# Copies, a reciprocal and a convolution tap moved to ScalarE, and the last four scan units of mamba moved to the next loop body

## The chip, the cores and the metric

The kernel runs on one core of one Trainium2 chip. Its time is the device time of one execution in microseconds. Before the change three runs gave 7035.72, 7050.86 and 7061.73 us, median 7050.86. A core has TensorE (PE, matmuls and transposes, results in PSUM banks), VectorE (DVE), ScalarE (ACT), GpSimd (POOL) and SyncE (SP, which issues the DMAs here). Each engine works through its own instructions in order; they wait for one another on semaphores.

## The reference

Six layers follow one another on x (32 batches of 256 tokens, 256 features), each in the form x = layernorm(x + layer(x)):

```
x = LN(x + causal attention, 16 heads of 32)                      attn0
x = LN(x + mLSTM(q = x, k = v = ctx), 8 heads)                    mlstm
x = LN(x + gated columns: 16 columns, top 1, then LN)             ffn0
x = LN(x + mamba(x))                                              mamba
x = LN(x + masked cross-attention to ctx, 16 heads of 16)         xattn
x = LN(x + attention among the top 128 tokens by gate, 16 heads)  moe
```

Three details matter here. mLSTM divides by a normaliser: `C_norm = C / (max(|sum C|, exp(-max_log_D)) + 1e-6)`. Mamba begins with a causal depthwise convolution of 4 taps, `xc = silu(conv(xi) + b)`, and its core is a recurrence over the 256 tokens, for 512 channels with 16 states each: `h = exp(dt*A)*h + dt*B*x`, `y = sum(h*C)`, then `(y + Dp*xc)*silu(z)` and an output projection. The softmaxes of attn0, xattn and moe have their probabilities with the queries on the partitions, and these are transposed before the product with v.

## The kernel before

All is float32 except some masks and one-hot tables. One batch is 256 tokens, as two tiles of 128 partitions. The layers are cut into steps with names such as attn0_t3 or mamba_u7, and these into three stages: FIRST (attn0, mlstm, ffn0), SECOND (mamba), THIRD (xattn, moe). A loop body works on three batches at once: FIRST of batch b, SECOND of b-1, THIRD of b-2. There are a first body with FIRST alone, one with FIRST and SECOND, 30 bodies with all three (`Fori(2, NB)`), one with SECOND and THIRD, and one with THIRD. Between bodies all engines drain, SyncE clears the semaphores (L382) and lets the next body begin ("turn").

Within a body every engine runs through one list, ORDER (L99), written out by hand or by a planner, and does its own part of each step. So an instruction stands behind all of the earlier steps on its engine. PSUM results go through a ring of 7 banks in the order of the steps (`Ring`, FILLS); PAIRED names results which need two neighbouring banks, WITH names a result whose bank is freed with another's. An eighth bank, ybank, holds the sums of mamba.

The steps that the change touches:

- attn0_s / attn0_t / attn0_o: scores of two heads into two banks, their maxima on VectorE (L1142, L1143), exponentials on ScalarE (L873, L874); attn0_t transposes the probabilities into banks aTA (512 columns) and aTB (256 columns), VectorE copies aTA (L1150) and ScalarE aTB (L834) to pT; attn0_o multiplies with v.
- xattn_s / xattn_t: likewise for four heads; maxima L1366, exponentials L1017, xTA copied by VectorE (L1374) and xTB by ScalarE (L1026), 512 columns each. moe_t has one bank, copied by VectorE (L1435).
- mlstm_o: VectorE builds the normaliser in rinv (L1195 to L1197), takes the reciprocal (L1198) and multiplies (L1199).
- mamba_x, xi, z: transposes of x3 (x3T), the projection's halves; ScalarE copies xi to xp (L834) and takes the Silu of z (L965). mamba_conv: VectorE multiplies the last tap and adds the bias for four channel tiles (L1286), then adds three more taps (L1291); ScalarE's Silu makes xc (L969). mamba_bc, dt, sp: B, C and dt, softplus (L847, L848, L978, L979), the products (L1298, L1300). SyncE stores the rows of dt and of dt*xc in DRAM (L1639) and loads them back spread over the partitions (rep, L1602), for the channel tiles ct = 0 and 1; rep(2) and rep(3) follow at mamba_u4 and mamba_u8.
- the scan: 16 units u, with 4 units to a channel tile. mamba_m makes dBx in hs (VectorE, L1310), mamba_u makes dA (four exponentials on ScalarE, L988) and scans (VectorE, L1317), mamba_c multiplies by C (VectorE, L1322), mamba_s sums over the states (TensorE, L640), and mamba_y gates after each fourth unit (L1330, L1333). dA and hs have two slots each, so m of unit u waits until the sum of unit u-2 is done.
- mamba_out (TensorE's projection from xc, L415; VectorE's addition, L1337) and mamba_ln end the stage. They are the last of ORDER but for ffn0_res.

The buffers of mamba share room: xp lies over dtR[0] and the start of dtR[1], mT and xd over dxR, and cvF and dtF are hs[0] and hs[1].

## Time and profile before

| | |
|---|---|
| profiled execution | 7055.1 us |
| its span | 7053.4 us, mean granted TensorE clock 0.834 |
| PE busy | 5565.6 us (79%) |
| DVE busy | 5248.9 us (74%) |
| ACT busy | 3563.8 us (51%) |
| POOL busy | 273.2 us (4%) |
| DMA | 318.29 MB, mean 45 GB/s |

A busy time is that in which at least one instruction of the engine ran; the share is of the span. In groups of instructions the busy time is the sum for the whole execution and the mean is of a single instruction's duration, which may overlap with that of the next. The granted clock is given as a share of full speed, so 1.00 is 2.4 GHz and 0.50 is 1.2 GHz. The chain that ended last is shared among DMA 29%, DVE 26%, PE 25%, issue 8%, ACT 7%.

### The profile page before, as it was taken

The numbers are of one execution on the slowest core, as the hardware profiler recorded it, in microseconds if no ns is written. First come the engines' busy times: TensorE is split into PE (matmuls) and PEld (weight loads), VectorE is DVE, ScalarE is ACT, GpSimd is POOL, SyncE is SP. The second block draws the span as 40 slices with busy tenths as digits, with TensorE's granted clock in tenths as the row PEclk, the third lists the DMA queues.
The fourth block names the chain that finished last, engine by engine and source line by source line (L and its number), as shares of the span: only waits on it lengthen the run. The fifth ranks groups of instructions, "written<-read, shape, count | busy, mean of one in ns | idle before, by whom it ended". The sixth has DMA issues, their size and how long they took to land.

```text
span 7053.4 us, 106774 instructions
## 1 busy us (share of the span) xinstructions
PE 5565.6 (79%) x40130; PEld 3835.2 (54%) x40130; DVE 5248.9 (74%) x8234; ACT 3563.8 (51%) x8903; POOL 273.2 (4%) x239
## 2 busy tenths in 40 slices
PE   5688787888778887778887788887788887788865
PEld 3455555555555555555555555555555555555543
DVE  2677778777778777788777787777887777877776
ACT  2455554555455555545555455555555555454543
POOL 0000000000000000000000000000000000000000
PEclk7688888888888888888888888888888888888877
DMA  1111111111101111111111111111111111111110
GB/s 59 51 52 40 48 42 43 50 47 43 48 33 50 53 42 48 41 41 50 53 37 49 38 44 53 47 43 46 38 46 53 43 49 41 39 50 53 37 49 15
DMA packets 132078, 318.29 MB, mean 45 GB/s; under 512 B 12577, under 2 KB 80313, under 8 KB 123217
## 3 DMA queue, kind: packets, MB, share of 16 engines
q1 hardware_dynamic: 131536, 310.76, 13.4%
q8 instruction: 378, 6.19, 0.4%
q14 instruction: 164, 1.34, 0.1%
HBM read 267.69 MB, written 42.99 MB: 44 GB/s over the span
## 4 chain that ended last, share of the span: by engine, by line
DMA 29%; DVE 26%; PE 25%; issue 8%; ACT 7%; SPq 3%; POOL 2%; DVEq 0%; ACTq 0%
DMA x<-in_x 18%; DMA second<-dx_rows 6%; PE bank L406 5%; DMA dx_rows<-second 4%; DVE second L1322 3%; DVE second L1310 3%; PE bank L674 3%; DVE second L1317 3%; SPq L1639 2%; DVE first L1198 2%; PE bank L446 2%; POOL first L1500 1%; PE ybank L640 1%; PE bank L481 1%; PE bank L397 1%
## 5 line engine op out<-in xcount | busy, mean ns | idle before, releaser
L1317 DVE TENSOR_TENSOR_SCAN second<-second 128x1024 f32<-128x1024 f32 x512 | 1177.5, 2321 | 2.9 <-ACT second L988 2.8
L988 ACT ACTIVATE second<-second,anew 128x255 f32<-128x255 f32 x2048 | 856.3, 501 | 60.4 <-DMA second<-dt_rows 51.4
L1310 DVE TENSOR_TENSOR second<-second 128x1024 f32<-128x1024 f32 x512 | 617.9, 1218 | 331.5 <-DMA second<-dx_rows 242.0
L1322 DVE TENSOR_TENSOR second<-second 128x1024 f32<-128x1024 f32 x512 | 628.2, 1252 | 0.0
L1017 ACT ACTIVATE third<-bank,xnm 128x256 f32<-128x256 f32 x1024 | 397.5, 478 | 289.2 <-DVE xnm L1366 288.0
L640 PE MATMUL ybank<-second,sumi 128*32 128x256 f32 x4096 | 372.4, 458 | 169.7 <-DVE second L1322 169.3
L873 ACT ACTIVATE first<-bank,nmx 128x256 f32<-128x256 f32 x512 | 245.9, 480 | 500.0 <-DVE nmx L1143 497.4
L1366 DVE TENSOR_REDUCE xnm<-bank 128x4 f32<-128x1024 f32 x256 | 309.9, 1221 | 106.9 <-PE bank L674 106.3
L397 PE MATMUL bank<-ident,x 128*128 128x128 f32 x640 | 130.2, 365 | 314.9 <-issue 218.4
L674 PE MATMUL bank<-third 32*128 32x256 f32 x2048 | 343.1, 459 | 0.0
L1286 DVE TENSOR_SCALAR second<-second,convw,convb 128x256 f32<-128x256 f32 x128 | 44.2, 409 | 370.5 <-ACT second L834 370.5
L684 PE MATMUL bank<-ident,third 128*128 128x128 f32 x2048 | 286.0, 281 | 20.4 <-ACT third L1017 20.4
L640 PEld LDWEIGHTS ybank<-second,sumi 128*32 128x32 f32 x4096 | 108.6, 121 | 348.5 <-DVE second L1322 285.1
L397 PEld LDWEIGHTS bank<-ident,x 128*128 128x128 f32 x640 | 102.5, 189 | 349.2 <-issue 255.0
L674 PEld LDWEIGHTS bank<-third 32*128 32x128 f32 x2048 | 202.3, 213 | 144.8 <-issue 125.3
L684 PEld LDWEIGHTS bank<-ident,third 128*128 128x128 f32 x2048 | 226.7, 143 | 97.8 <-issue 51.3
L406 PE MATMUL bank<-xT,first 128*128 128x256 f32 x1024 | 263.5, 422 | 0.0
L446 PE MATMUL bank<-first 32*128 32x256 f32 (+1 forms) x2048 | 261.5, 377 | 0.0
L1298 DVE TENSOR_TENSOR second<-second 128x1024 f32<-128x1024 f32 x32 | 39.2, 1225 | 297.7 <-ACT second L979 297.7
L415 PE MATMUL bank<-first 128*128 128x256 f32 x1024 | 229.6, 382 | 32.3 <-DVE first L1253 32.3
L834 ACT ACTIVATE first<-bank 128x256 f32<-128x256 f32 (+1 forms) x448 | 202.8, 477 | 102.6 <-PE bank L513 67.2
L406 PE MATMUL bank<-second,win 128*128 128x256 f32 x1024 | 254.0, 411 | 0.3 <-ACT second L834 0.3
(292 smaller groups left out, 12542.1 us busy)
## 6 DMA issues: line engine op xcount, KB each, us to landing
second<-dt_rows SPq DMA_DIRECT2D x128, 512.0 KB
second<-dx_rows SPq DMA_DIRECT2D x128, 512.0 KB
first<-in_wproj SPq DMA_DIRECT2D x32, 1024.0 KB, 4.9
first<-in_wcols SPq DMA_DIRECT2D x32, 1024.0 KB, 4.8
second<-bc_rows SPq DMA_DIRECT2D x256, 128.0 KB, 3.0
dt_rows<-second SPq DMA_DIRECT2D x128, 128.0 KB
dx_rows<-second SPq DMA_DIRECT2D x128, 128.0 KB
x<-in_x SPq DMA_DIRECT2D x33, 256.0 KB, 2.8
```

The source lines that it names most:

```text
L397: last = pe.transpose(bk[:, d * T + t * P:d * T + t * P + P], src[:, t, d * P:d * P + P], ident[:, :])
L406: last = mm(bk[:, m * n:(m + 1) * n], w[:, k, (m0 + m) * P:(m0 + m + 1) * P], src[:, k, 0:n], start=(k == 0), stop=(k == kt - 1))
L446: last = mm(bk[:, c:c + (qt + 1) * P], qT[o:o + 32, j, qt * P:(qt + 1) * P], kT[o:o + 32, j, 0:(qt + 1) * P], start=False, stop=(qt == 0), ...
L640: last = mm(ybank[32 * g:32 * g + 32, 0:T], sumi[:, :], hs[u % 2][:, g, :], start=(ng == 0), stop=(ng == NP - 1))
L674: last = mm(bk[:, m * T:(m + 1) * T], xqm[o:o + 32, m, j, qt * P:(qt + 1) * P], xkT[o:o + 32, j, :], start=False, stop=(m == 1), skip_grou ...
L684: last = pe.transpose(bk[:, m * P:(m + 1) * P], xpr[:, u % 2, m * T + k * P:m * T + (k + 1) * P], ident[:, :])
L988: last = A(dA[u % 2][:, g, 1:T], dtR[ct % 2][:, g, 1:T], ACT.Exp, scale=anew[:, 4 * ct + g, ng:ng + 1])
L1017: last = A(xpr[:, u % 2, (m0 + m) * T:(m0 + m + 1) * T], bk[:, m * T:(m + 1) * T], ACT.Exp, bias=xnm[:, u % 2, m0 + m:m0 + m + 1])
L1310: TTn(hs[u % 2], dxR[ct % 2], brep[:, ng, :].unsqueeze(1).to_broadcast([P, 4, T]), ALU.mult).then_inc(sig("dBx_ready"), 1)
L1317: dve.tensor_tensor_scan(flat, dA[u % 2].rearrange("p g t -> p (g t)"), flat, 0.0, ALU.mult, ALU.add).then_inc(sig("scanned"), 1)
L1322: TTn(hs[u % 2], hs[u % 2], crep[:, u % NP, :].unsqueeze(1).to_broadcast([P, 4, T]), ALU.mult).then_inc(sig("hc_ready"), 1)
L1366: dve.tensor_reduce(xnm[:, u % 2, :], pair.rearrange("p b (m k) -> p (b m) k", m=2), AX.X, ALU.max, negate=True).then_inc(sig("xattn_max"), 1)
```

## The change

Work moved from VectorE to ScalarE: the copies of aTA, xTA and moe's transposes (aTA and aTB, and xTA and xTB, become neighbouring banks, and one ScalarE copy takes both); in mlstm_o the addition of 1e-6 and the reciprocal become exp(-ln(r + 1e-6)), with a signal each way; in the convolution the last tap with the bias becomes two activations per bank ahead of xi's copy. attn0's six transposes are spread over both banks, three and three.

The stages are cut anew (CUT = 12): SECOND ends after unit 11 and y2, and units 12 to 15, y3, mamba_out and mamba_ln open THIRD, so one body later. In that body they stand ahead of the next batch's mamba steps in each buffer's use, and waits are added: mamba_x on ScalarE waits for the four dBx, mamba_xi for the four dA and sums, mamba_z for y3's gating, mamba_conv for mamba_out's matmuls. rep(2) and rep(3) are issued at mamba_y0 and mamba_y1, and the turn waits for the loads. ORDER is written anew.

```diff
+CUT = 12
+def units(a, b):
+    return [s for u in range(a, b + 2) for s in
+            ([f"mamba_s{u - 2}"] if u - 2 >= a else []) + ([f"mamba_m{u}"] if u < b else [])
+            + ([f"mamba_c{u - 1}"] if a <= u - 1 < b else []) + ([f"mamba_u{u}"] if u < b else [])
+            + ([f"mamba_y{(u - 2) // NP}"] if u - 2 >= a and (u - 2) % NP == NP - 1 else [])]
+SECOND = (["mamba_x", "mamba_xi", "mamba_z", "mamba_conv", "mamba_bc", "mamba_dt", "mamba_sp"] + units(0, CUT))
+THIRD = (units(CUT, NU) + ["mamba_out", "mamba_ln", "xattn_c", "xattn_x", "xattn_kv", "xattn_q", "xattn_s0"]
...
-PAIRED = ("aSA", "mKA", "xSA", "fSA")
-WITH = {"mKB": "mKA"}
+PAIRED = ("aSA", "aTA", "mKA", "xSA", "xTA", "fSA")
+WITH = {"aTB": "aTA", "mKB": "mKA", "xTB": "xTA"}
 ORDER = """
+    mamba_m12 attn0_x mamba_m13 mamba_u12 mamba_u13 mamba_c12 mamba_c13 mamba_m14 mamba_m15 mamba_u14 mamba_u15
+    mamba_x attn0_q mamba_c14 mamba_c15 attn0_k mamba_s12 mamba_s13 attn0_v mamba_xi mamba_y3 attn0_s0 mamba_s14
+    mamba_s15 attn0_s1 mamba_z mamba_conv mamba_out mamba_ln xattn_c mamba_bc attn0_t0 mamba_dt attn0_s2 mamba_sp
+    xattn_x attn0_t1 mlstm_c xattn_kv attn0_t2 attn0_s3 attn0_s4 xattn_q attn0_o0 attn0_t3 attn0_t4 attn0_s5
+    attn0_s6 xattn_s0 xattn_s1 attn0_s7 mamba_m0 mamba_m1 attn0_t5 mamba_u0 mamba_c0 attn0_t6 attn0_t7 attn0_o1
+    mamba_u1 xattn_t0 attn0_o2 attn0_o3 xattn_t1 mamba_s0 xattn_s2 xattn_s3 mamba_m2 mamba_c1 attn0_out mamba_u2
+    xattn_t2 xattn_t3 attn0_ln xattn_s4 xattn_s5 mlstm_x mamba_s1 mamba_c2 mamba_m3 mamba_m4 mamba_u3 xattn_o0
+    mamba_s2 mamba_c3 mamba_u4 xattn_t4 xattn_t5 xattn_s6 xattn_s7 mamba_c4 mlstm_gates mamba_m5 mamba_y0
+    mlstm_scans mamba_u5 mamba_s3 mamba_s4 xattn_t6 xattn_t7 mamba_m6 mamba_c5 mlstm_acol mlstm_ebc mamba_u6
+    mlstm_p0 mamba_m7 mlstm_p1 mamba_u7 mamba_s5 mlstm_p2 mlstm_p3 mlstm_o0 mlstm_o1 mamba_c6 xattn_o1 mlstm_mean
+    mamba_c7 xattn_out mlstm_var mlstm_hn xattn_ln mlstm_ln moe_gate ffn0_x mamba_s6 mamba_s7 mamba_m8 mamba_m9
+    moe_rank mamba_u8 mamba_u9 ffn0_in ffn0_c0 ffn0_c1 ffn0_c2 ffn0_c3 ffn0_gate mamba_c8 moe_pick ffn0_top moe_qkv
+    moe_s0 moe_s1 moe_s2 moe_t0 mamba_y1 moe_s3 mamba_s8 mamba_c9 moe_t1 ffn0_m0 ffn0_m1 ffn0_m2 mamba_m10 ffn0_m3
+    mamba_s9 moe_t2 moe_t3 mamba_m11 mamba_u10 mamba_c10 mamba_u11 moe_o0 moe_o1 mamba_c11 ffn0_out moe_out moe_y
+    mamba_s10 moe_ln ffn0_ln mamba_y2 ffn0_res mamba_s11
...
 ScalarE, attn0_t:
-                            copy_out(f"aTB{p}", pT[:, p % 4, 512:768])
+                            pair = ring.both(act, f"aTA{p}", f"aTB{p}")
+                            A(pT[:, p % 4, :].rearrange("p (h n) -> p h n", h=2), pair[:, :, 0:384], ACT.Copy)\
+                                .then_inc(ring.free(f"aTA{p}"), 1)
 ScalarE, mlstm_o:
+                            act.wait_ge(sig("norm_ready"), j + 1)
+                            link(A(r, r, ACT.Ln, bias=epsc[:, 1:2]))
+                            A(r, r, ACT.Exp, scale=-1.0).then_inc(sig("norm_inverse"), 1)
 ScalarE, mamba_x, xi, z, conv:
+                                act.wait_ge(sig("dBx_ready"), rest(steps))
...
+                                act.wait_ge(sig("dA_ready"), rest(steps))
+                                act.wait_ge(sig("y_summed"), rest(steps))
                             for i in range(2):
+                                bk = ring.made(act, f"xi{i}")
+                                for ct in (2 * i, 2 * i + 1):
+                                    A(cvF[:, ct, :], bk[:, ct % 2 * T:(ct % 2 + 1) * T], ACT.Identity,
+                                      scale=W["convw"][:, ct, KC - 1:KC], bias=W["convb"][:, ct:ct + 1])
                                 copy_out(f"xi{i}", xp[:, 2 * i:2 * i + 2, KC - 1:])
...
+                                act.wait_ge(sig("yb_ready"), rest(steps) // NP)
...
+                                ring.made(act, "y3")
 VectorE, mlstm_o:
-                            link(TTn(r, bk[:, T:2 * T], r, ALU.max))
-                            link(TS(r, r, 1e-6, None, ALU.add))
-                            link(dve.reciprocal(r, r))
+                            TTn(r, bk[:, T:2 * T], r, ALU.max).then_inc(sig("norm_ready"), 1)
+                            dve.wait_ge(sig("norm_inverse"), j + 1)
 SyncE:
-                        elif s in ("mamba_u4", "mamba_u8"):
-                            sp.wait_ge(sig("scanned"), int(s[7:]))
-                            rep(int(s[7:]) // NP + 1)
+                        elif s in ("mamba_y0", "mamba_y1"):
+                            ct = int(s[7:])
+                            sp.wait_ge(sig("scanned"), nth(steps, NP * ct) + NP)
+                            rep(ct + 2)
```

`rest(steps)` is 4 where the body holds the last four units and 0 elsewhere; `nth(steps, u)` is a unit's place within its body: units 12 to 15 come first there, as 0 to 3, and unit u below 12 as u + 4 (u in the second body).

## Rows read from the trace of the kernel before

**Rows 1.** Busy time by stretch: PE, PEld, DVE, ACT, POOL, PEclk, DMA, GB/s.

```profile
374.70:6798.80 6424.10, 5179.87 (x37621) 3576.67 (x37621) 4914.29 (x7710) 3334.35 (x8340) 247.57 (x182) 0.84 0.14 45
2733.70:2792.30 58.60, 52.16 (x278) 39.55 (x278) 24.03 (x44) 37.26 (x81) 1.78 (x3) 0.91 0.22 67
2792.30:2948.70 156.40, 120.15 (x976) 79.27 (x976) 139.78 (x214) 73.98 (x197) 6.49 (x5) 0.81 0.11 37
```

**Rows 2.** Waits of DVE: who for whom, us in total, times, longest.

```profile
DVE second L1286 <- ACT second L834: 370.5, 32, 12.2
DVE second L1310 <- DMA second<-dx_rows: 242.0, 32, 16.6
```

**Rows 3.** Timeline, body from 2733.7: start, us, engine, line, shapes, count, idle before.

```profile
2737.33 2.79 PE L397 MATMUL bank<-ident,x 128*128 128x128 f32 x12 [7.62 <-issue]
2751.88 1.05 ACT L969 ACTIVATE second<-second 128x1024 f32<-128x1024 f32 x1
2792.27 1.23 DVE L1310 TENSOR_TENSOR second<-second 128x1024 f32<-128x1024 f32 x1 [6.78 <-DMA second<-dx_rows]
```

**Rows 4.** Groups of DVE instructions that leave it.

```profile
L1150 DVE COPY first<-bank 128x512 f32<-128x512 f32 x256 | 169.3, 682 | 6.1 <-PE bank L458 6.1
L1374 DVE COPY third<-bank 128x512 f32<-128x512 f32 x256 | 170.9, 678 | 22.8 <-PE bank L684 22.8
L1435 DVE COPY third<-bank 128x512 f32<-128x512 f32 x128 | 84.3, 678 | 12.9 <-PE bank L754 12.9
L1198 DVE RECIPROCAL first<-first 128x256 f32<-128x256 f32 x64 | 112.2, 1753 | 2.2
L1197 DVE TENSOR_SCALAR first<-first 128x256 f32<-128x256 f32 x64 | 18.8, 294 | 2.2
L1286 DVE TENSOR_SCALAR second<-second,convw,convb 128x256 f32<-128x256 f32 x128 | 44.2, 409 | 370.5 <-ACT second L834 370.5
```

**Rows 5.** Groups of ACT instructions, shapes apart.

```profile
L834 ACT ACTIVATE first<-bank 128x256 f32<-128x256 f32 x256 | 97.0, 396 | 15.1 <-PE bank L463 13.2
L1026 ACT ACTIVATE third<-bank 128x512 f32<-128x512 f32 x256 | 156.6, 614 | 18.9 <-PE bank L684 14.6
L943 ACT ACT_TABLE_LOAD x32 | 41.1, 1283 | 0.6
```

**Rows 6.** Groups of DVE instructions of scan, taps and maxima.

```profile
L1317 DVE TENSOR_TENSOR_SCAN second<-second 128x1024 f32<-128x1024 f32 x512 | 1177.5, 2321 | 2.9 <-ACT second L988 2.8
L1322 DVE TENSOR_TENSOR second<-second 128x1024 f32<-128x1024 f32 x512 | 628.2, 1252 | 0.0
L1291 DVE SCALAR_TENSOR_TENSOR second<-second,convw 128x256 f32<-128x256 f32 x384 | 160.6, 481 | 3.4
L1366 DVE TENSOR_REDUCE xnm<-bank 128x4 f32<-128x1024 f32 x256 | 309.9, 1221 | 106.9 <-PE bank L674 106.3 <-ACT third L1017 0.5
```

**Rows 7.** Groups of PE instructions.

```profile
L406 PE MATMUL bank<-second,win 128*128 128x256 f32 x1024 | 254.0, 411 | 0.3 <-ACT second L834 0.3
L415 PE MATMUL bank<-wout,second 128*128 128x256 f32 x512 | 171.6, 508 | 64.3 <-DVE second L1333 64.3
L640 PE MATMUL ybank<-second,sumi 128*32 128x256 f32 x4096 | 372.4, 458 | 169.7 <-DVE second L1322 169.3
L446 PE MATMUL bank<-first 32*128 32x256 f32 (+1 forms) x2048 | 261.5, 377 | 0.0
L684 PE MATMUL bank<-ident,third 128*128 128x128 f32 x2048 | 286.0, 281 | 20.4 <-ACT third L1017 20.4
```

**Rows 8.** Busy time in one stretch.

```profile
2862.00:2878.00 16.00, 12.86 (x68) 8.11 (x72) 15.09 (x29) 8.37 (x24) 0.00 (x0) 0.50 0.19 67
```

**Rows 9.** Busy time of the bodies outside the loop.

```profile
175.90:374.70 198.80, 133.86 (x791) 89.38 (x792) 133.10 (x185) 81.64 (x196) 7.18 (x7) 0.72 0.14 46
6799.00:6969.20 170.20, 94.19 (x660) 60.93 (x658) 118.16 (x153) 68.54 (x167) 1.62 (x2) 0.75 0.12 41
6969.20:7053.40 84.20, 56.24 (x464) 39.26 (x464) 33.82 (x72) 30.45 (x82) 1.26 (x1) 0.83 0.02 7
```

More of the change, by code:

```diff
@@ L115, with nth, rest @@
 """.split()
 assert sorted(ORDER) == sorted(FIRST + SECOND + THIRD)
+def nth(steps, u):
+    return u - CUT if u >= CUT else u + rest(steps)
+def rest(steps):
+    return NU - CUT if "mamba_out" in steps else 0
 def part(*stages):
```

161 lines of the change are left out of this document (65 added, 96 removed).

## The prediction

> **What bounds the kernel now.** I read the page's busy shares and slices first, then the start instructions of SyncE to cut the span into bodies, then the windows of the loop and of one body, then VectorE's waits, then the timeline of the same body. The 30 bodies of the loop take 6424.1 us, 214.1 us each; the other 629 us are the set-up, two bodies ahead and two behind [rows 1]. In each body VectorE is busy for 4914.3/30 = 163.8 us and TensorE for 172.7 us, so neither fills it. The body from 2733.7 to 2948.7 falls into two parts [rows 1]. In the first 58.6 us VectorE works 24.0 us (41%) and TensorE 52.2 (89%). In the other 156.4 us VectorE works 139.8 us (89%), TensorE 120.2 (77%) at a mean granted clock of 0.81. The border is the first product of the scan, mamba_m0, which waits for the dx rows out of DRAM. VectorE's two large waits lie ahead of it: 370.5 us in 32 times until ScalarE has copied xi, and 242.0 us in 32 times for dx_rows, 7.6 each [rows 2]. So the kernel is bound in turn by a chain (x3T, xi, convolution, bc, dt, softplus, rows to DRAM and back; 58.6 us) and by VectorE's queue. A gain must come from fewer VectorE microseconds after m0, or from VectorE work moved ahead of m0.
>
> **What the offload removes.** Per body, from the groups' busy time over 32 batches [rows 4]: attn0's copy of aTA 169.3/32 = 5.29 us, xattn's of xTA 170.9/32 = 5.34, moe's 84.3/32 = 2.63, the reciprocal 112.2/32 = 3.51, its addition of 1e-6 18.8/32 = 0.59, the convolution's last tap 44.2/32 = 1.38. Sum 18.7 us; VectorE keeps 145.1.
>
> **What it adds on ScalarE.** A copy of 256 elements is 0.40 us and one of 512 is 0.61 [rows 5]; the Silu of 1024 takes 1.05 [rows 3]. So 768 elements are about 0.83, and each attn0_t grows by 0.43, each xattn_t by 0.44: 16 of them, 7.0 us. Four moe copies at 0.61 are 2.5; two Ln and two Exp of 256 at about 0.40 each 1.6; four taps at 0.4 1.6. Sum 12.7, against 3334.4/30 = 111.1 now [rows 1]: 124, under two thirds of any body I consider. It hides beside VectorE, unless a copy queues behind exponentials. The new order also puts ffn0_c0 to c3 right behind ffn0_in, with the gate's exponentials after them: of the table loads one pair (to Exp and back to Gelu) falls away, 2 x 1.28 = 2.6 us [rows 5], which I count at nothing.
>
> The new wait: in mlstm_o VectorE now stands while ScalarE does Ln and Exp, at least 0.8 us and with the handoffs about 1.1, twice: 2.2 us idle. Queued behind it are VectorE's products of hT, moe and scan steps. If ScalarE is just then in a unit of scan exponentials (four at 0.5) it is up to 2 us more each; below, it cannot cost less than 0.8. I take 2.2.
>
> The pairing of aTA/aTB and xTA/xTB in neighbouring banks frees both at once. Its cost lies between 0 and, where the second half waited for a later bank, some 0.5 us a step on TensorE (16 steps, 8 us); nearest is the transpose group, where TensorE waited only 20.4 us in 2048 matmuls for ScalarE [rows 7]. I take 0.
>
> **What the cut of the scan moves.** Units 12 to 15 (scan 1177.5/512 = 2.30 us, c 628.2/512 = 1.23 and m, the same shape, as c: 4.76 us each [rows 6], 19.0 together), y3, mamba_out and mamba_ln (0.9 + 2.4 on VectorE, eight passes at the 0.35 to 0.48 us that 256 elements take in the taps [rows 4, 6]) go to the start of the next body, where VectorE now idles. But they stand ahead of the chain: xi on ScalarE waits for all four sums (xp, cvF lie over dtR and hs), and the convolution's Silu waits for TensorE's mamba_out, as it overwrites xc. I walk it, from the clear. A body's first matmul comes 3.6 us in [rows 3]; I give VectorE the same. m12, m13, two scans, two c: 9.5 us, to 13. m14 waits for s12 on TensorE, behind both transposes, q and k; 16 matmuls of a projection are 254.0/64 = 4.0 us [rows 7], so s12 comes at about 14. m14, m15, scans, c: 9.5 more, 23.5; s15 at 24.5. TensorE in the meantime does v and xi. y3 to 25.5; ScalarE's taps and xi copies 2.7 us, 27.5; two score maxima and three taps (160.6/32 = 5.0 us [rows 6]) on VectorE, 32.5. TensorE: attn0_s1, z (4.0), mamba_out (171.6/32 = 5.4 mixed clock, [rows 7]) end at 34 to 35. The Silu ends at 36. Now it ends at 2752.93, 19.2 us in, and m0 starts 39.3 us after it [rows 3]; 36 + 39.3 = 75.3, and attn0's t0 and s2 stand between bc and softplus on ScalarE: m0 at 76, that is 17 us later than now.
>
> SP's part moves too: rep(2) and rep(3), two DMAs each, are issued at y0 and y1 rather than u4 and u8. m8 is far behind y0, so I price this at 0; bounds: nothing, or one load latency as m0's 7.6 us each [rows 2]. Rep(3) is now a body early, so the wait of the turn for it is over long before. Nothing new is on GpSimd but waits; its copies of x3 are wanted only at mamba_out.
>
> **The sum for a body.** VectorE ahead of m0: 24.0 now, less the tap 1.4, the seven copies ordered there 4.7, two xattn maxima 2.4 (309.9/256 = 1.21 each [rows 6]), plus those of attn0_s4 to s7 at the same 1.2, 4.8, units 19.0, y3, out and ln 3.3, attn0_o0 0.4: 43.0 us. Left behind m0: 145.1 - 43.0 = 102.1. At today's 89.4% that is 114.2, with the norm's waits 116.4. TensorE's work is the same 172.5. Ahead of m0: 52.2, plus the sums 372.4/128 = 2.9, mamba_out 5.4, three more attn0 score steps at 1.5 (261.5/256 = 1.0 and the mask 0.5), one transpose step and o0 2.3, less two xattn score steps and four transpose steps (286.0/256 = 1.1 each [rows 7]), 8: 59.3. Left: 113.2. A mean clock of 0.81 over 156.4 us is 59 us at 1.2 GHz and the rest at 2.4. One such stretch, 2862 to 2878, is at 0.50 throughout and TensorE is busy in 12.9 of its 16 us [rows 8]; at that 80%, some 47 of the 120 us are worked at half rate and cost about 23 more than at the full one. The stretch began behind a gap in which TensorE waited. With VectorE's work 11% less there are fewer gaps; I take a third of the 23, 8. 105.2 at the 89% which TensorE reaches ahead of m0 is 118.2; with 1.3 for the norm's waits, in which it has nothing either, 119.5. TensorE is thus as near to the bound as VectorE (116.4), and I take the larger. Body: 76 + 119.5 = 195.5, 18.6 less; x 30 = 558 us.
>
> The Trainium skill, page "TensorE: Matmul & The Clock Gate", section "HAM oscillation", says matmuls that come in bursts between waits lose the full rate again and again. The half-rate stretch agrees [rows 8]; by that rule alone a body that stays bursty keeps its 23 us, and the sum would be some 8 us a body higher.
>
> The outer bodies [rows 9]: the first is only FIRST's chain, unchanged. The second (198.8) loses the units, out, ln, half of the copies: -28. The one before last (170.2): m0 17 later, then 79 instead of 112: -16. The last (84.2) gains units, out and ln: +29. Sum -15. So 7055.1 - 558 - 15 = 6482, and as the execution is 4 us over the median of the runs, 6480.
>
> **Rivals.**
> (B) TensorE's queue takes over behind m0 without a better clock. 113.2 us at 89% would be 127, body 203: 7055 - 11.1 x 30 - 15 = 6710. For it: TensorE's work is untouched and its share must rise from 77%. Against: what it waits for is VectorE (169.3 us for the c products, against 20.4 for ScalarE's exponentials [rows 7]).
> (C) Fewer gaps give the clock back almost whole, VectorE sets the pace at 95%: 102.1/0.95 + 2 = 110, body 186: 7055 - 28 x 30 - 15 = 6200. For it: VectorE's 89% of now already bears TensorE's half rate. Against: m0 may also be late.
> (D) Slower. TensorE behind m0 keeps its present share of 77%, since the in-order queues now alternate with ScalarE's copies as they did with VectorE's: 113.2/0.77 = 147, body 223, 7055 + 8.9 x 30 - 15 = 7310. It decides below a share of 113.2/138 = 82% at today's clock. Against: the share is what VectorE's saturation left it.
> (E) No change: m0 comes at 95, as attn0's steps ahead of it queue on TensorE at half rate, and 119.5 follow: 214.5, 7050. Nothing ahead of m0 now runs at a mean clock below 0.91 [rows 1].
>
> **How the numbers follow.** Forecast 0.56, B 0.20, C 0.15, D 0.05, E 0.04. The forecast's own range is 6380 to 6600 (3.5 us a body either way). With B and most of C the range is 6230 to 6740. A measurement of this kernel tells about 0.5% from no change. Faster: 0.56 + 0.20 + 0.15 = 0.91, plus 0.01 of E's near side 0.92; same 0.03; slower 0.05.
>
> **What would show it.** In the profile after: a loop body of 193 to 198 us; VectorE about 145 us in each; first m0 product at 72 to 80 us after the clear; mean granted clock above 0.84; ScalarE about 122; the reciprocal's place on VectorE idle about 1.1 us twice. Wrong: m0 beyond 85, or TensorE's busy time a body still 172 with a share behind m0 under 85%, or long waits of TensorE for ScalarE's copies.

## The result and the profile after

The kernel after takes 6771.28 us (median; 6759.22 to 6802.51), the kernel before 7051.32 us beside it on the same chip: a ratio of 0.9611, 95% interval 0.9574 to 0.9648. The change is worth 280 us. The forecast was 6480 us with a range of 6230 to 6740, so the sign and the order of size held, the gain was half of the one forecast, and the time lies 31 us outside the range.

First the page's busy time, and the windows of the loop and of one body of it, cut at mamba_m0's first product. The columns of a window are its ends, its length, then the busy time and count of PE, PEld, DVE, ACT and POOL, the granted clock, the DMA share and GB/s.

```profile
span 6757.4 us, 106291 instructions
PE 5423.4 (80%) x40130; PEld 3751.0 (56%) x40130; DVE 4738.2 (70%) x7338; ACT 3825.4 (57%) x9223; POOL 222.9 (3%) x239
357.00:6464.50 6107.50, 5027.78 (x37620) 3488.26 (x37620) 4438.12 (x6870) 3576.41 (x8640) 199.12 (x180) 0.84 0.14 47
2607.40:2680.40 73.00, 62.62 (x432) 45.55 (x436) 41.27 (x60) 50.74 (x115) 1.95 (x3) 0.92 0.17 53
2680.40:2812.30 131.90, 107.17 (x830) 71.49 (x821) 106.76 (x169) 68.46 (x174) 4.69 (x3) 0.77 0.12 44
```

A body of the loop takes 6107.50/30 = 203.6 us, where it took 214.1 [rows 1]. VectorE is busy 147.9 us of it, where it was 163.8; TensorE 167.6, where it was 172.7. The first part of the body is 14 us longer (it now holds the cut units), the second 24.5 us shorter. But in this second part VectorE is busy for 81% where it was for 89%, TensorE for 81% where it was for 77%, and the granted clock is 0.77 where it was 0.81 [rows 1]. Neither engine is near the bound, and TensorE lost clock. As the granted clock has two levels, a mean of 0.77 over 131.9 us is 61 us at 1.2 GHz (an estimate from the window), where it was 59 of the longer stretch before.

The bodies outside the loop, in the same columns:

```profile
35.25:173.07 137.82, 95.63 (x594) 66.08 (x594) 37.95 (x92) 46.21 (x113) 4.38 (x3) 0.78 0.06 20
173.07:357.00 183.93, 125.46 (x743) 83.59 (x744) 101.92 (x149) 79.43 (x184) 5.11 (x5) 0.73 0.16 49
6464.50:6636.20 171.70, 99.82 (x660) 64.00 (x660) 110.58 (x137) 75.37 (x175) 1.95 (x3) 0.69 0.13 41
6636.20:6757.40 121.20, 74.37 (x512) 48.77 (x512) 47.40 (x81) 43.28 (x104) 1.26 (x1) 0.74 0.02 5
```

Against [rows 9] the second body is 14.9 us shorter, the one before last 1.5 longer, the last 37.0 longer. With the set-up and the first body, which end 2.8 us earlier, all of this comes to 649.9 us, 20.6 more than before.

Where do the engines stand? These are the waits of VectorE, TensorE and ScalarE in the whole execution (who for whom, us in total, times, longest), with the groups of the moved copies:

```profile
DVE second L1338 <- issue: 375.7, 30, 13.4
DVE second L1345 <- ACT second L1022: 219.0, 87, 4.7
DVE first L1231 <- ACT first L934: 65.5, 64, 1.0
ACT second L1022 <- DMA second<-dt_rows: 171.0, 32, 13.8
PE bank L493 <- ACT first L894: 153.3, 32, 9.2
PE bank L414 <- issue: 315.1, 29, 11.1
L1060 ACT ACTIVATE third<-bank 128x1024 f32<-128x1024 f32 x256 | 252.1, 1013 | 91.1 <-PE bank L697 90.7
L894 ACT ACTIVATE first<-bank 128x768 f32<-128x768 f32 x256 | 201.3, 811 | 9.4 <-PE bank L476 7.6 <-PE bank L493 1.7
```

L1338 is the first product of a scan unit, L1345 the scan, L1022 ScalarE's exponentials for it, L894 the copy of attn0's probabilities, L1231 the multiplication behind mlstm's reciprocal, L414 a body's first transposes. The 375.7 us of L1338 are VectorE's idle time just ahead of m0. The scan waits 219.0 us for ScalarE in 87 places; before, all 512 scans had 2.9 us of idle time ahead of them [rows 6]. Some 129 us of this is scan 12 at the start of each body (4.29 us in the body read here, 30 times), so about 90 lie elsewhere. TensorE's waits in the kernel before, for comparison:

```profile
PE bank L397 <- issue: 218.4, 29, 7.8
PE bank L441 <- DVE first L1150: 116.5, 31, 12.7
```

The first is the wait for a body's first transposes, across the end of the body before. It was 7.5 us a body and is 10.9 now; in the run with the cut alone (e2 below) it is 313.0 us, with the offload alone (e1) 218.6, so it comes with the cut. The second is a wait of TensorE for VectorE's copy of the probabilities, so a wait of this kind was there before; now it is for ScalarE's copy. The timeline of one place shows how (start, us, engine, line, operation, count, idle before and what ended it):

```profile
2675.34 1.70 ACT L1022 ACTIVATE second<-second,anew 128x255 f32<-128x255 f32 x4 [4.68 <-DMA second<-dt_rows]
2676.95 1.48 ACT L894 ACTIVATE first<-bank 128x768 f32<-128x768 f32 x2
2677.88 1.51 PE L493 MATMUL bank<-first 128*32 128x256 f32 x16 [4.53 <-ACT first L894]
2680.49 2.36 DVE L1338 TENSOR_TENSOR second<-second 128x1024 f32<-128x1024 f32 x2 [12.27 <-issue]
```

The copy (L894) stands on ScalarE's queue behind exponentials that wait 4.68 us for their rows from DRAM, and TensorE stands 4.53 us for the copy. This gap lies just ahead of m0 in time, at 2680.49, and the lower clock behind it:

```profile
2670.00:2675.00 5.00, 3.34 (x46) 2.39 (x46) 0.00 (x0) 0.66 (x1) 0.00 (x0) 1.00 0.27 93
2675.00:2680.40 5.40, 2.52 (x32) 1.74 (x36) 0.00 (x0) 5.02 (x12) 0.00 (x0) 0.59 0.26 103
2688.00:2692.00 4.00, 4.00 (x15) 1.91 (x16) 2.71 (x4) 0.57 (x2) 0.00 (x0) 0.50 0.11 41
2692.00:2696.00 4.00, 4.00 (x14) 2.77 (x11) 2.44 (x3) 2.60 (x8) 0.00 (x0) 0.50 0.00 0
```

### The profile page after: what moved, and what is told of

The parts are those of the page before. It is cut to its first block and busy times, and to the rows that moved or that the text cites. A ratio compares the mean times of both kernels' runs of the same rounds, so it can differ in the third digit from the quotient of the medians.

```text
span 6757.4 us, 106291 instructions
## 1 busy us (share of the span) xinstructions
PE 5423.4 (80%) x40130; PEld 3751.0 (56%) x40130; DVE 4738.2 (70%) x7338; ACT 3825.4 (57%) x9223; POOL 222.9 (3%) x239
## 5 line engine op out<-in xcount | busy, mean ns | idle before, releaser
L1345 DVE TENSOR_TENSOR_SCAN second<-second 128x1024 f32<-128x1024 f32 x512 | 1158.9, 2279 | 219.1 <-ACT second L1022 219.0
L1022 ACT ACTIVATE second<-second,anew 128x255 f32<-128x255 f32 x2048 | 859.2, 501 | 216.9 <-DMA second<-dt_rows 171.0
L1338 DVE TENSOR_TENSOR second<-second 128x1024 f32<-128x1024 f32 x512 | 612.7, 1218 | 507.8 <-issue 375.7
L1351 DVE TENSOR_TENSOR second<-second 128x1024 f32<-128x1024 f32 x512 | 616.7, 1215 | 2.3
L652 PE MATMUL ybank<-second,sumi 128*32 128x256 f32 x4096 | 407.0, 487 | 250.4 <-DVE second L1351 130.8
L414 PE MATMUL bank<-ident,x 128*128 128x128 f32 x640 | 141.8, 375 | 452.3 <-issue 315.1
L414 PEld LDWEIGHTS bank<-ident,x 128*128 128x128 f32 x640 | 100.8, 190 | 491.4 <-issue 350.6
L1181 DVE TENSOR_REDUCE nmx<-bank 128x2 f32<-128x512 f32 x256 | 175.9, 687 | 208.7 <-PE bank L463 206.1
L1060 ACT ACTIVATE third<-bank 128x1024 f32<-128x1024 f32 x256 | 252.1, 1013 | 91.1 <-PE bank L697 90.7
L697 PEld LDWEIGHTS bank<-ident,third 128*128 128x128 f32 x2048 | 260.4, 157 | 61.1 <-issue 46.2
L493 PE MATMUL bank<-first 128*32 128x256 f32 (+1 forms) x2048 | 150.1, 424 | 153.3 <-ACT first L894 153.3
L423 PE MATMUL bank<-second,win 128*128 128x256 f32 x1024 | 237.3, 385 | 2.0 <-ACT second L847 2.0
L463 PE MATMUL bank<-first 32*128 32x256 f32 (+1 forms) x2048 | 238.1, 350 | 0.0
```

What stands on the lines that cost most here:

```text
L423: last = mm(bk[:, m * n:(m + 1) * n], w[:, k, (m0 + m) * P:(m0 + m + 1) * P], src[:, k, 0:n], start=(k == 0), stop=(k == kt - 1))
L652: last = mm(ybank[32 * g:32 * g + 32, 0:T], sumi[:, :], hs[k % 2][:, g, :], start=(ng == 0), stop=(ng == NP - 1))
L697: last = pe.transpose(bk[:, m * P:(m + 1) * P], xpr[:, u % 2, m * T + k * P:m * T + (k + 1) * P], ident[:, :])
L1022: last = A(dA[k % 2][:, g, 1:T], dtR[ct % 2][:, g, 1:T], ACT.Exp, scale=anew[:, 4 * ct + g, ng:ng + 1])
L1060: A(xpT[:, g % 2, :, :, qt * P:(qt + 1) * P], pair.rearrange("p k (m q) -> p k m q", m=4), ACT.Copy).then_inc(ring.free(f"xTA{u}"), 1)
L1338: TTn(hs[k % 2], dxR[ct % 2], brep[:, ng, :].unsqueeze(1).to_broadcast([P, 4, T]), ALU.mult).then_inc(sig("dBx_ready"), 1)
```

## The experiments

The runs form four groups. Each group ran on one chip, with runs of the kernel before beside it (medians 7029.98 for e1 to e4, 7045.37 for e5 to e8, 7020.36 for e9 to e12, 7045.44 for e13 to e16). Across groups I compare ratios, times 7,050 us. An interval is 0.1 to 0.4% either way, so such a difference is good to some 20 to 30 us.

**The two parts of the change apart.** e1 is the kernel before with every ScalarE edit of the change (paired transposes, copies, reciprocal, tap) in the old order and with the old stages.

```diff
-                            TS(r, r, 1e-6, None, ALU.add)
-                            dve.reciprocal(r, r)
+                            TTn(r, bk[:, T:2 * T], r, ALU.max).then_inc(sig("norm_ready"), 1)
+                            dve.wait_ge(sig("norm_inverse"), j + 1)
...
+    PAIRED = ("aSA", "aTA", "mKA", "xSA", "xTA", "fSA")
```

> The kernel before with the offload alone (copies of aTA, xTA and moe, the reciprocal, the tap on ScalarE), its old order and stages. Theory 1 (the offload pays nearly what VectorE is relieved of, about 16 us a body, as VectorE's queue is the bound behind the first scan product): about 6570 us, and the shortfall of the whole change then lies in the new order. Theory 2 (the moved work now stands in ScalarE's queue, where scan exponentials and score exponentials hold it up, so half of the relief is lost): 6800 to 6850 us. Theory 3 (nearly all is lost, the gain of the change is the cut's): 7000 or more.

Measured: 7035.77 us, ratio 1.0004 (0.9993 to 1.0016): nearly all of the offload is lost, as theory 3 said. e2 is the other half: the cut and the new order, and all copies, the reciprocal and the tap on VectorE.

```diff
 against the kernel after (arguments shortened to ...)
-PAIRED = ("aSA", "aTA", "mKA", "xSA", "xTA", "fSA")
+PAIRED = ("aSA", "mKA", "xSA", "fSA")
...
-                            A(xpT[...], pair.rearrange(...), ACT.Copy)
+                            dve.tensor_copy(xpT[...], bk[...])
```

> The changed kernel with the whole offload taken back: copies, reciprocal and tap on VectorE, but units 12 to 15, mamba's output and the new order as in the change. Theory 1: the cut alone gains nothing or loses, 7050 to 7150 us. Theory 2: the two parts add up, so about 7000 us. Theory 3: the cut carries the gain, about 6850 us. In the loop body the first scan product should stand 73 to 78 us behind the clear in all.

Measured: 7240.66 us, ratio 1.0295 (1.0276 to 1.0315), slower than any of the three theories. So one half brings nothing, the other costs 3%, and both together bring 4%. In e2 the waits and the timeline show where TensorE stands:

```profile
PE bank L702 <- DVE first L1177: 202.0, 30, 7.4
PE bank L498 <- DVE first L1177: 79.7, 32, 14.4
PE bank L687 <- DVE third L1399: 185.2, 61, 4.6
2839.32 2.36 DVE L1337 TENSOR_TENSOR second<-second 128x1024 f32<-128x1024 f32 x2 [7.93 <-issue]
2841.60 0.68 DVE L1177 COPY first<-bank 128x512 f32<-128x512 f32 x1
2842.43 1.94 PE L702 MATMUL bank<-ident,third 128*128 128x128 f32 x8 [6.94 <-DVE first L1177]
...
2845.66 1.28 DVE L1177 COPY first<-bank 128x512 f32<-128x512 f32 x2
```

VectorE's copy of the probabilities (L1177) stands behind mamba_m0 (L1337), which stands 7.93 us idle while the rows travel; TensorE needs the bank that the copy frees and stands 6.94 us. The third wait is for VectorE's copy of xattn's probabilities (L1399). With the copies on ScalarE, m0 no longer holds them up, only the exponentials that wait for their rows (4.68 us above). e8 leaves only these two kinds of copies on ScalarE and gives the rest back to VectorE:

```diff
-                            A(fpT[:, g, :, :], bk[:, :].rearrange(...), ACT.Copy)
+                            dve.tensor_copy(fpT[:, g, :, :], bk[:, :].rearrange(...))
...
+                            link(dve.reciprocal(r, r))
+                                last = TS(cvF[:, ct, :], xp[:, ct, KC - 1:], ...)
```

> The kernel after, with mlstm's reciprocal, the convolution's tap and moe's copies given back to VectorE; what stays on ScalarE is the copies of the probabilities of attn0 and xattn alone. The cut and the order are the change's. The cut without any of the offload ran 7,241 us, the whole change 6,771 us. Theory A (the two parts of the change work on each other through one thing: on VectorE these copies stand behind mamba_m0, which waits for its rows from DRAM, and TensorE's banks stay full meanwhile): most of the 470 us comes back with them alone; with the reciprocal's 38 us and some 2 us a body for the tap and moe's copies the time is 6,810 to 6,900 us. Theory B (it is VectorE's load in sum, 16 us a body, that decides): the copies are about half of the busy time moved, so about half of the 470 us comes back, 6,960 to 7,050 us. A 0.7, B 0.3.

Measured: 6861.26 us, ratio 0.9755 (0.9728 to 0.9782). From 1.0295 to 0.9755 is 381 of the 482 us between e2 and the kernel after, for about 10.6 of the 18.7 us a body that the forecast had leave VectorE: 79% of the effect for 57% of the load. The time is inside theory A's range and far from theory B's. It doesn't separate A from every form of B, though. VectorE's busy time falls from 5303.2 us in e2 to 4977.6 in e8, by 326, and e9 below finds a price of one us for each us on VectorE in the kernel after. At that price the load alone gives some 330 of the 381 us. That TensorE stands behind the copies is shown by the waits, and in the timeline that m0 holds one of them up; how much of the 381 us it makes is not shown. No run puts the same load on VectorE at another place. The reciprocal by itself:

```diff
-                            dve.wait_ge(sig("norm_inverse"), j + 1)
+                            link(TS(r, r, 1e-6, None, ALU.add))
+                            link(dve.reciprocal(r, r))
```

> The changed kernel with only mlstm's reciprocal and the addition of 1e-6 back on VectorE (two of 1.75 and 0.29 us a body) and without the wait for ScalarE (1.02 us idle twice a body in the profile after). If VectorE's time there counts one for one: 2 x (2.04 - 1.02 - 0.4) us a body more, +35 us, 6805. If that stretch is bound by the chain mlstm product, ScalarE, VectorE and not by VectorE's load: the same number, since the chain itself is shorter by about 1 us each with ScalarE. If the hand-off cost what it saves: 6770.

Measured: 6809.32 us, ratio 0.9684 (0.9665 to 0.9703): 51 us more than the kernel after by the ratios, 38 by the medians. Two of the three theories gave this number, so it doesn't decide between them.

**TensorE's clock.** e4 is the kernel after with 34 matmuls a body in the loop whose results nobody reads, put where TensorE idles, each into the bank that the next step opens. The trace shows each of these float32 matmuls as two MATMUL instructions (2060 in all; ten more matmuls lie in the body behind the loop).

```diff
+FILL = {'attn0_o1': 9, 'mamba_s4': 7, 'mlstm_ebc': 3, 'mlstm_hn': 5, 'ffn0_x': 7, 'moe_t0': 3}
...
+                        bk = ring.open(pe, next(f for x in after for f in FILLS.get(x, [])))
+                        for _ in range(FILL[s]):
+                            mm(bk[:, 0:T], ident[:, :], W["xwq"][:, 0, :], start=True, stop=True)
```

> The changed kernel with 34 extra float32 matmuls of 256 columns in each loop body, results overwritten, placed in TensorE's queue ahead of six steps where it stood idle in the profile after (ahead of attn0_o1, mamba_s4, mlstm_ebc, mlstm_hn, ffn0_x, moe_t0), into the bank that is opened next. It only keeps TensorE busy. Theory 'clock': the mean granted clock of 0.77 behind the first scan product costs time on the path; it rises to 0.9 or above and the body is 4 to 10 us shorter: 6470 to 6650 us. Theory 'chains': TensorE's rate is not what the body waits for; the clock rises, the time stays at 6770 within 40, or is longer by the filler where the gaps were shorter than it (34 x 0.43 = 14.6 us a body at the most).

Measured: 6533.98 us, ratio 0.9288 (0.9271 to 0.9306), 228 us less, 7.6 a body. The same two windows of a body, ahead of and behind m0:

```profile
2707.60:2782.50 74.90, 69.00 (x482) 51.52 (x482) 41.45 (x60) 51.10 (x115) 1.95 (x3) 0.92 0.17 52
2782.50:2905.20 122.70, 104.50 (x851) 72.31 (x840) 106.09 (x169) 67.89 (x174) 4.69 (x3) 0.90 0.13 47
```

The clock behind m0 goes from 0.77 to 0.90 and the stretch from 131.9 to 122.7 us, with more matmuls and less busy time on TensorE. The two stretches don't hold quite the same matmuls: with the first of them TensorE is further along when m0 starts (482 instructions for 432). e5 and e6 do the same to the kernel before (49 such matmuls in twelve of its gaps) and to e1 (46, not the 42 of its expectation).

```diff
+FILL = {'attn0_s5': (7, 'aSB5'), 'xattn_s4': (2, 'xSA4'), 'attn0_o3': (3, 'aO3'), 'mlstm_x': (4, 'x1T'), ...}
```

> The kernel before, with 49 matmuls a body whose results nobody reads, each 256 columns wide, issued in twelve of TensorE's idle places ahead of the step that opens the same PSUM bank. Nothing of the change is in it. It leaves nothing of the computation out. Theory A (TensorE's granted clock costs time in the kernel before as in the kernel after, where such matmuls gave 237 us back, 8 us a body): the mean clock rises from 0.83 to about 0.90 and the time falls by 4 to 8 us a body over 30 bodies, to 6,800 to 6,930 us. Theory B (the kernel before is held by VectorE, which is 89% busy behind the mark of mamba_m0, so that a faster TensorE only waits longer): the clock rises in the same way, and the time stays within 0.5% of 7,050 us. Theory C (the added matmuls lie in gaps that were needed): slower, up to 7,200 us. I hold A at 0.5, B at 0.35.

> The offload alone in the old order and old stages (the copies of the probabilities, mlstm's reciprocal and a tap of the convolution on ScalarE), with 42 such unread matmuls a body in TensorE's idle places of that kernel. The offload alone ran 0.0004 from the kernel before, although it takes 18 us of VectorE's busy time from each body. Theory A (it brought nothing because the time that VectorE gained was lost again at a half clock of TensorE): with the clock held up the offload shows its worth, at least 100 us less than the kernel before with its own filler, so some 6,700 to 6,800 us. Theory B (the offload gives nothing because no chain of the old order ends on VectorE's load; only the order after uses it): within 1% of the kernel before with filler. I hold A at 0.45, B at 0.45.

Measured: e5 6825.64 us, ratio 0.9695 (0.9679 to 0.9711); e6 6869.58 us, ratio 0.9761 (0.9744 to 0.9778). Behind m0 they look like this, e5 first:

```profile
2701.50:2848.70 147.20, 126.79 (x1068) 87.92 (x1066) 139.69 (x214) 73.20 (x197) 6.37 (x3) 0.93 0.11 39
```

```profile
2709.40:2859.60 150.20, 131.75 (x1082) 91.99 (x1080) 128.03 (x197) 82.54 (x211) 4.40 (x3) 0.92 0.11 39
```

The clock cost the kernel before as much as the kernel after (215 and 228 us), so the change didn't depend on it: with the clock held up in both, the change is worth 287 us (0.9695 to 0.9288), without 274. In e5 VectorE reaches 139.69/147.20 = 95% behind m0. In e6 it has 11.7 us less to do and the stretch is 3 us longer: the offload in the old order is no gain at a high clock either (theory B). Part of the reason stands in the waits of VectorE in e1:

```profile
DVE second L1292 <- ACT second L829: 408.1, 32, 13.4
DVE second L1311 <- DMA second<-dx_rows: 273.3, 32, 19.0
DVE xnm L1367 <- PE bank L669: 171.4, 154, 4.4
DVE second L1318 <- ACT second L995: 118.4, 69, 5.0
```

Before these were 370.5 and 242.0 [rows 2], 106.3 and 2.8 [rows 6]. Together they are 249.6 us more, 7.8 a body: the xi wait, m0's wait for its rows, the score maxima waiting for TensorE, and the scan waiting for ScalarE, which now has the copies ahead of its exponentials.

**The price of a microsecond on each queue.** Each of these runs computes something twice behind m0, into the same place.

```diff
 e9, e13, e15 (VectorE, four a body)
+                            if u >= 4:
+                                link(dve.tensor_reduce(xnm[:, u % 2, :], pair..., AX.X, ALU.max, negate=True))
 e10 (ScalarE, six a body)
+                            if u >= 2:
+                                link(A(xpT[...], pair.rearrange(...), ACT.Copy))
 e14, e16 (ScalarE, ten a body)
+                                if u >= 3:
+                                    link(A(xpr[...], bk[:, 0:T], ACT.Exp, bias=xnm[:, u % 2, m0:m0 + 1]))
 e11 (TensorE, twelve a body)
+FILL: 'xattn_s4': (4, ...), 'ffn0_c0': (4, ...), 'moe_s2': (4, ...)
```

> The kernel after, with the maximum of xattn's scores computed twice in xattn_s4 to s7 (the same rows into the same place), all behind mamba_m0: four VectorE instructions of 1.21 us more, 4.8 us a body, and nothing else. It asks what a microsecond of VectorE is worth behind m0. Against the kernel after (6,771 us). Theory A (VectorE still sets the pace there, as the sum of the prediction had it with 102 us at 89%): each microsecond costs one, so 4.8 x 31 = 150 us, 6,920 us. Theory B (VectorE's 107 of 132 us have slack, and TensorE with its clock sets the pace): 0 to 50 us more, 6,771 to 6,820 us. The reciprocal given back to VectorE, 4.1 us of work less 2.1 us of wait, cost 38 us, which lies between. A 0.4, B 0.4, between them 0.2.

> The kernel after, with the copy of xattn's probabilities made twice in xattn_t2 to t7 (the same rows into the same place), behind mamba_m0: six ScalarE instructions of 0.82 us more, 4.9 us a body. It asks what a microsecond of ScalarE is worth, as the change put 8 us a body there. Against the kernel after (6,771 us). Theory A (ScalarE, at 59% of the body, hides it): 6,771 to 6,805 us. Theory B (its in-order queue is on the path, since TensorE's banks come free only by its copies and VectorE's scans wait for its exponentials): 3 to 5 us a body, 6,860 to 6,920 us. A 0.5, B 0.35, between them 0.15.

> The kernel of the run with the new order of the beginning and the unread matmuls (6,494 us, clock 0.90), with twelve more unread matmuls a body where TensorE had no gap behind m0: four each ahead of xattn_s4, ffn0_c0 and moe_s2, 12 x 0.38 = 4.6 us of TensorE. Theory A (with the clock held up TensorE still sets the pace behind m0, where its gaps over 0.9 us are four): each microsecond costs one, 140 us, 6,630 us. Theory B (another engine does): 0 to 40 us, 6,494 to 6,535 us. A 0.55, B 0.2, between them 0.25.

> The kernel before, with the maximum of xattn's scores computed twice in xattn_s4 to s7, as in the run on the kernel after: four VectorE instructions of 1.22 us more behind mamba_m0, 4.9 us a body. In the kernel after they cost 158 us, a microsecond for each. The offload alone took 18 us a body off this kernel's VectorE and brought nothing. Theory A (VectorE sets the pace behind m0 here too, as the prediction read it from its 89%; then the offload's gain was eaten by what it put on ScalarE and by the waits between the two): 140 to 170 us more, 7,160 to 7,190 us where the kernel before runs 7,020. Theory B (VectorE's load has no price in this order, which is why taking it off brought nothing): within 0.5% of the kernel before. A 0.55, B 0.25, between them 0.2.

> The kernel before, with one of the two exponentials of each half of xattn's scores computed twice in xattn_s3 to s7: ten ScalarE instructions of 0.48 us more, 4.8 us a body, nearly all behind mamba_m0. In the kernel after six repeated copies of 1.02 us, 6.1 us a body, cost 105 us. Theory A (a microsecond of ScalarE has a price here as well, 0.5 to 0.8; 8 us a body more on ScalarE then eat 4 to 6 of what the offload takes from VectorE): 75 to 120 us more. Theory B (ScalarE, at half of the body, hides it): less than 0.5% more. A 0.5, B 0.35, between 0.15.

> The fastest version so far (6,382 us, granted clock 0.946), with the same four repeated maxima of 1.22 us on VectorE, 4.9 us a body. Theory A (a microsecond of VectorE costs one whatever TensorE's clock): 150 us more, a ratio to the kernel before of 0.93. Theory B (with a fast TensorE VectorE has less to wait for and is nearer to the bound: the price stays one or rises; with a slow one it was TensorE's gaps and the clock lost in them that made it dear, so here it is half): 60 to 90 us. A 0.65, B 0.35.

> The same fastest version, with the ten repeated exponentials of 0.48 us on ScalarE, 4.8 us a body. Theory A (ScalarE's share of the miss is its own and independent of the clock: its microsecond costs 0.5 to 0.7 here too): 75 to 105 us more, a ratio of about 0.923. Theory B (what ScalarE's load costs is TensorE's gap behind it and the clock lost there; with the gaps filled elsewhere it costs little): less than 40 us. A 0.55, B 0.45.

The copy repeated in e10 has 1024 elements and took 1018 ns, not the 0.82 us of its expectation, so it adds 6.1 us a body. The work is in 32 batches, e11's in the 30 of the loop. e11's matmuls are two instructions each, as the groups of e7 and e11 show:

```profile
L417 PE MATMUL bank<-xwq,ident 128*128 128x256 f32 x2040 | 479.2, 384 | 0.0
L417 PE MATMUL bank<-xwq,ident 128*128 128x256 f32 x2760 | 679.6, 395 | 0.0
```

In e7 one matmul is busy for 2 x 479.2/2040 = 0.47 us, not the 0.38 of the expectation. In e11 the group's busy time rises by 200.4 us, since some now run at the lower clock.

| run | on the kernel | queue | added us | ratio (interval) | cost us | us per us |
|---|---|---|---|---|---|---|
| e13 | before | VectorE | 4 x 1.22 x 32 = 156 | 1.0109 (1.0088 to 1.0130) | 77 | 0.5 |
| e14 | before | ScalarE | 10 x 0.48 x 32 = 154 | 1.0063 (1.0041 to 1.0084) | 44 | 0.3 |
| e9 | after, 0.9611 | VectorE | 156 | 0.9836 (0.9815 to 0.9857) | 159 | 1.0 |
| e10 | after, 0.9611 | ScalarE | 6 x 1.02 x 32 = 195 | 0.9760 (0.9734 to 0.9786) | 105 | 0.5 |
| e15 | e12, 0.9097 | VectorE | 156 | 0.9305 (0.9278 to 0.9332) | 147 | 0.9 |
| e16 | e12, 0.9097 | ScalarE | 154 | 0.9347 (0.9328 to 0.9367) | 176 | 1.1 |
| e11 | e7, 0.9236 | TensorE | 12 x 0.47 x 30 = 169 | 0.9514 (0.9491 to 0.9538) | 196 | 1.2 |

The last column is good to 0.1 to 0.2. ScalarE's busy time rose by 139 us in e14 and 142 in e16, a little less than the 154 of the table; by that its prices there are 0.3 and 1.2. In the kernel before, VectorE, busy for 89% behind m0, had a price of one half. In the kernel after and in the filled ones, no queue is free: each microsecond on VectorE costs one, on TensorE one or a little more (1.0 by the 200 us), on ScalarE half (copies) to a whole (exponentials ahead of the transposes). Several of the guesses missed: e13 fell between its theories, e14 below its theory A, and e16, at 176 us, above both of its own. In e10 the mean clock is 0.838 where it was 0.833, so ScalarE's price there isn't lost clock. In e16 lost clock is a part of it: the clock falls from 0.946 to 0.932, TensorE is busy 99 us more with the same matmuls (5817.4 for 5718.0), and the scans wait 114.2 us for exponentials, for 5.7 in e12. Queues that cost about one each at 81% busy are not "the bound and its cover"; they take turns.

**Better versions.** e7 adds a new beginning of the order to e4.

```diff
-    mamba_m12 attn0_x mamba_m13 mamba_u12 mamba_u13 ... mamba_x attn0_q mamba_c14 mamba_c15 attn0_k mamba_s12 mamba_s13 attn0_v
+    mamba_m12 mamba_m13 mamba_u12 mamba_u13 attn0_x ... mamba_x attn0_q mamba_s12 mamba_s13 mamba_c14 mamba_c15 attn0_k mamba_xi
```

> The kernel after, with the unread matmuls of the run that held the clock up (34 a body) and a new order of the body's beginning: the exponentials of scan units 12 and 13 stand ahead of the copy of x0T on ScalarE, so that VectorE's scan 12 does not wait 4.3 us for them; the scans 12 and 13 stand ahead of attn0's k, mamba_xi ahead of v, v behind the first block of probabilities, and the scores 0 and 1 are moved to either side of scans 14 and 15. Against that run without the new order (6,534 us). Theory A (the chain from the clear of the body to mamba_m0 runs through scan 12's wait and VectorE's 12 us of idle time just before m0): the mark of m0 comes about 3 us earlier and the time is 30 x 3 = 90 us less, about 6,440 us. Theory B (the stretch behind m0 is fixed by its own work and takes back what comes earlier): within 0.5% of 6,534 us. Theory C (the moved scores and v leave TensorE short in the middle): slower, 6,560 to 6,650 us. A 0.5, B 0.25, C 0.25.

Measured: 6494.08 us, ratio 0.9236 (0.9213 to 0.9259): 37 us less, of the 90 of theory A. m0 didn't come earlier (75.6 us behind the clear, 74.9 in e4), and scan 12 no longer waits for ScalarE; what little was gained lies behind m0 (118.7 us for 122.7). The mechanism of A was wrong: the scans' idle time for ScalarE went from 132.3 us to 5.6 and brought no earlier m0, so that wait wasn't on the path. e12 fills the gaps that e7 has left:

```diff
+FILL: 'mamba_dt': (6, 'dt0'), 'mlstm_p0': (3, 'mMA0'), 'mamba_s0': (3, 'xSA2'), 'moe_pick': (4, 'xsel')
+                    for _ in range(12):    # behind the last step of the body
+                        mm(banks[i][:, 0:T], ident[:, :], W["xwq"][:, 0, :], start=True, stop=True)
```

> The same kernel of 6,494 us with more unread matmuls only where TensorE is idle: three ahead of mamba_s0, six ahead of mamba_dt, three ahead of mlstm_p0, four ahead of moe_pick, and twelve behind the last step, where TensorE has nothing for 7 us until the clear; the body's first 8 us ran at a granted clock of 0.50 behind that wait. Theory A (the clock at the start and at 36 us is worth what it was elsewhere): the first 8 us come back by 2 to 3 us and the rest by 1, so 60 to 120 us less, 6,375 to 6,435 us. Theory B (TensorE's late start of 3.9 us behind the clear loses the full rate anyway, and the start waits for the scans): within 0.5% of 6,494 us. A 0.4, B 0.5, slower 0.1.

Measured: 6382.25 us, ratio 0.9097 (0.9072 to 0.9122). The first 8 us of a body and the stretch behind m0, in e7 and then in e12:

```profile
2689.20:2697.20 8.00, 4.11 (x14) 3.46 (x15) 7.46 (x5) 6.16 (x15) 0.00 (x0) 0.50 0.24 70
2764.80:2883.50 118.70, 102.95 (x910) 72.58 (x908) 105.90 (x169) 71.03 (x181) 4.68 (x3) 0.94 0.14 49
2645.30:2653.30 8.00, 3.85 (x13) 3.27 (x14) 7.52 (x5) 6.02 (x15) 0.00 (x0) 0.64 0.23 70
2718.00:2835.30 117.30, 109.39 (x984) 79.14 (x972) 106.00 (x169) 71.53 (x181) 4.69 (x3) 1.00 0.14 50
```

Theory A gave 60 to 120 us and 98 came, 3.3 a body. In the one body read here m0 starts 72.7 us behind the clear, where it was 75.6, and the stretch behind it, now at the full clock, is 1.4 us shorter; the start's clock is 0.64 where it was 0.50. e12 is the fastest kernel of the study, 9.0% under the kernel before and 5.3% under the kernel after, though 62 matmuls a body of it are for nothing but the clock.

## Why the prediction was right and where it failed

- **m0's place: right.** 76 us forecast, 73.0 measured; VectorE's load ahead of it 43.0 and 41.3. The steps inside were partly off and cancelled, which is luck: VectorE begins 0.5 us behind the clear, not 3.6, and then its scan 12 waits 4.3 us for exponentials queued behind x0T's copy.
- **What leaves VectorE: the size was off.** 18.7 us a body forecast, 15.9 measured (163.8 to 147.9). In e1 the same work left in the old order, and 17.3 us went with it, so 1.4 of the 2.8 us come with the offload itself. A part of it is likely overlap: in a packed queue two copies of 0.68 us take 1.28 together (the last line of e2's timeline). Behind m0 VectorE was busy 106.8 us where 102.1 were forecast: 2.9 because less had left, and 1.7 because the part ahead of m0 held less.
- **The norm's new wait: right.** 65.5/32 = 2.05 us a body (2.2 forecast).
- **The outer bodies: mis-sized by 36 us.** Forecast -28, -16, +29 and nothing for the first; measured -14.9, +1.5, +37.0 and -2.8 for the first with the set-up. With these alone right the forecast would have been 6516. I took half of the copies and all the units off the second and counted no slower clock; it is 0.69 in the one before last, where it was 0.75 [rows 9].
- **"105.2 at the 89% which TensorE reaches ahead of m0": this step failed, and it decides.** The stretch behind m0 was to be 119.5 us and took 131.9. TensorE worked 107.2 us in it, only 2 more than forecast. But it was busy for 81%, not 89%: it stood idle for 24.7 us where the sum left it 14.3 (119.5 less 105.2). That is 10.4 of the 12.4 us. Of the idle time 6.9 us lie at the body's end, where TensorE has nothing left while VectorE finishes; the wait across the end grew from 7.5 to 10.9 us a body with the cut, and the prediction put this at nothing. Others are gaps of 3.45 and 2.27 us ahead of sums of the scan and of 2.36 and 3.19 in front of transposes, all four for VectorE. The sum took the larger of two engines' loads over a share, that is, it treated the other queues as cover. The prices of e9 and e10 say that there is no cover behind m0: VectorE at 1.0 and ScalarE at 0.5.
- **"With VectorE's work 11% less there are fewer gaps; I take a third of the 23, 8": the reason failed.** The time at half rate behind m0 didn't shrink (59 and 61 us, by the two windows), and the mean clock fell from 0.81 to 0.77. TensorE's busy time did fall, by 5.1 us a body (172.7 to 167.6), of the 8 forecast; with the clock where it was, I can't say by what. That a better clock was there to be had is shown by e4: held up by other means it gave 7.6 us a body, and the stretch behind m0 was 122.7 us. The Trainium skill, page "TensorE: Matmul & The Clock Gate", section "HAM oscillation", says that matmuls in bursts between waits lose the full rate again and again. The clock agrees, 0.77 for 0.81 in a body that stayed bursty. The prediction's own sum by that rule is 203.5 us a body, and 203.6 was measured. That they meet is luck in part: m0 came 3 us earlier than in the sum, TensorE was busy 6 us less behind it than the 113.2 of that case, and its idle time made up for both.
- **ScalarE "hides beside VectorE": failed.** Its load rose by 8.1 us a body (111.1 to 119.2; 12.7 less the table loads were forecast) and by e14 and e10 a microsecond behind m0 costs 0.3 to 0.5 there. All of the rise lies ahead of m0 (37.3 to 50.7; behind it 74.0 to 68.5), so I can't turn this price into a part of the miss. The waits are where it could show: 153.3 us of TensorE for its copy, and 219.0 of scans for ScalarE, of which e7 took 127 away from e4's 132 for a gain of 37 us together with its other moves. "Unless a copy queues behind exponentials", the prediction said, and did not price it.
- **That VectorE's 89% was a bound: failed for the kernel before.** e13 gives its microsecond 0.5, e1 gives 17.3 us less of it nothing. By the prices the offload alone should have brought 17.3 x 0.5 - 11.2 x 0.3 - 1 = 4 us a body (the last term is the norm's wait of 2 us at 0.5). None came. The 7.8 us of longer waits above took a part of the 17.3; the rest stays open. The gain of the change needs both parts. The cut the prediction had right as a mechanism (VectorE work into the idle start), but alone it costs 3%; that the copies must leave VectorE's queue for the new order to pay, it did not say.
- **The rivals.** B (TensorE's queue takes over without a better clock; 6710) came nearest in time, with its 203 us a body, but not in its parts: it had 113.2 us of work at 89%, and 107.2 at 81% were measured. D's share of 77% wasn't reached, C's clock only with the filler. B's 6710 plus the outer bodies' 36 is 6746. The range's upper end hung on B's own value, with nothing above it but D.
- **The signs listed as wrong** appeared in part: long waits of TensorE for ScalarE's copies, and a share of TensorE behind m0 under 85%, though with 167.6 us of work a body and not 172. m0 was within what was named and ScalarE's load 3 us below it. The clock was to be above 0.84 and was 0.833, and VectorE was busy 147.9 us a body for the 145.

## What to carry to other kernels

A busy share near 90% on an in-order engine isn't yet a bound: add a known few microseconds to each queue and see what each costs, before counting what you take away. When work is moved across a wait for DRAM, ask what is queued behind that wait on the same engine and which bank it frees; here the copies behind it, moved to another queue, were worth 381 us in the new order, of which their load alone may make 330. And if TensorE's granted clock drops behind gaps, price it at no return unless a gap is shown to go; unread matmuls in the gaps gave 3% of the kernel after, with more of them and a small reordering 5%.
